# Two message stages of a four-layer graph network: an earlier exponential, earlier masks, a mask in PSUM, and one column per chunk moved from the scatter to the matrix sums

**Profiler page.** How to read it: one execution, slowest core, us unless ns; L and a number is a source line. 1 busy time by engine, 2 the same in 40 slices (tenths; PEclk the granted TensorE clock), 3 DMA queues, 4 the chain that set the end, 5 groups by cost and what they waited for, 6 DMA issues and landing times. The chain is left out here.

```text
span 24659.6 us, 360590 instructions
## 1 busy us (share of the span) xinstructions
PE 16181.2 (66%) x101303; PEld 11996.9 (49%) x101306; DVE 16508.2 (67%) x41461; ACT 4085.6 (17%) x8782; POOL 17282.8 (70%) x17318
## 2 busy tenths in 40 slices
PE   4211110366666636888874599999999946999993
PEld 3201110265555524555553355555555525777773
DVE  7679986288887825666663477777777754666664
ACT  0000000122222211111111111111111101222221
POOL 5777777577777756666662777777777765777774
PEclk8555555555555557888885799999999976999996
DMA  3211111011111101111111111111111120111112
GB/s 100 92 32 44 44 39 33 16 32 32 31 32 32 31 13 24 24 24 24 23 29 63 20 20 20 20 20 20 20 19 20 20 79 19 27 27 27 28 28 81
DMA packets 987740, 818.50 MB, mean 33 GB/s; under 512 B 576094, under 2 KB 891774, under 8 KB 978176
## 3 DMA queue, kind: packets, MB, share of 16 engines
q0 software_dynamic: 553728, 188.15, 6.1%
q1 hardware_dynamic: 340872, 293.56, 4.3%
q10 hardware_dynamic: 93024, 335.59, 3.5%
HBM read 418.06 MB, written 397.89 MB: 33 GB/s over the span
## 5 line engine op out<-in xcount | busy, mean ns | idle before, releaser
L1533 POOL DMA_INDIRECT msgs<-msg_msg,msg_pos x5000 | 4986.9, 997 | 2242.3 <-issue 1447.6
L1785 POOL DMA_INDIRECT sheaf_got<-table,sheaf_idx x3125 | 3299.2, 1056 | 952.7 <-issue 952.7
L1427 PE MATMUL sheaf_dps<-sheaf_dhotq,sheaf_dleft 128*128 x21000 | 3827.6, 340 | 0.0
L994 POOL DMA_INDIRECT gat_got<-table,gat_idx x3125 | 2963.1, 948 | 954.2 <-issue 952.1
L1427 PE MATMUL msg_dps<-msg_dhotq,msg_dleft 128*128 x15000 | 3002.9, 359 | 0.0
L1427 PEld LDWEIGHTS sheaf_dps<-sheaf_dhotq,sheaf_dleft 128*128 x21000 | 2107.9, 101 | 1501.7 <-issue 244.1
L1005 POOL DMA_INDIRECT ring<-table,src_all x2325 | 2216.6, 953 | 732.4 <-issue 708.0
L1336 PE MATMUL place_look_ps<-place_nexts,place_hot_at 98*128 98x128 f32 x5250 | 1716.5, 465 | 1160.8 <-DVE place_same L1241 976.1
L1605 PE MATMUL msg_fps<-ident,msg_outer 128*128 128x128 f32 x9375 | 1704.6, 296 | 953.3 <-ACT msg_flip L1659 919.2
L1659 ACT COPY msg_flip<-msg_fps 128x384 f32<-128x384 f32 (+1 forms) x3000 | 1473.0, 491 | 5020.6 <-PE msg_fps L1605 5015.2
L1427 PEld LDWEIGHTS msg_dps<-msg_dhotq,msg_dleft 128*128 x15000 | 1605.2, 111 | 1126.0 <-issue 376.5
(11 more groups left out here) (466 smaller groups left out, 29167.9 us busy)
## 6 DMA issues: line engine op xcount, KB each, us to landing
msg_ex<-ex SPq DMA_DIRECT2D x250, 400.0 KB
gat_sums<-gat_acc ACTq DMA_DIRECT2D x125, 675.0 KB, 3.1
msgs<-msg_msg,msg_pos POOLq DMA_INDIRECT x5000
tail_m<-msgs SPq DMA_DIRECT2D x21, 3000.0 KB
src_sums<-tail_acc ACTq DMA_DIRECT2D x21, 3000.0 KB, 16.6
gat_sums<-gat_acc ACTq DMA_DIRECT2D x125, 425.0 KB, 2.5
ring<-table,src_all POOLq DMA_INDIRECT x3125
ex<-zeros ACTq DMA_DIRECT2D x25, 2000.0 KB
```

Of the source, the lines that this page charges most:

```text
L994: pool.indirect_dma_start(got[b][:, j, :], None, table, bass.IndirectOffsetOnAxis(idx[b][:, j:j + 1], 0)).then_inc(gathered[b], 16)
L1427: last = pe.matmul(self.acc[:, n, 0:self.BQ], left, hot_q, start=False, stop=False, skip_group_check=True)
L1533: pool.indirect_dma_start(msgs, bass.IndirectOffsetOnAxis(pos[b][:, j:j + 1], 0), msg[b][:, j, :], None).then_inc(scattered[b], 16)
L1785: pool.indirect_dma_start(got[b][:, j, :], None, table3, bass.IndirectOffsetOnAxis(idx[b][:, j:j + 1], 0)).then_inc(gathered[b], 16)
```

**Starting point.**

- time, median of 3 runs: 24690.48 us (24659.93 to 24719.64)
- span of the profiled execution: 24659.6 us
- busy share of the span: POOL 70%, DVE 67%, PE 66%, ACT 17%
- scatters of the two message stages: 5000 (2375 and 2625), 997 ns each in the mean
- idle time between them that waited for nothing shown: 1447.6 us at 4721 of them
- first scatter of layer 1, last of layer 1, last of layer 3: 9379.9, 12916.8 and 24285.8 us
- products of the direct sums: 15000 in layers 1 and 3 at 359 ns, 21000 in layer 2 at 340 ns

**Reference program.**

```python
def layer1(node_features, edge_attr_e3nn, ...):          # edge_index = [src, dst]
    x_j = node_features[dst]
    m = einsum('ei,ej,ijh->eh', x_j, edge_attr_8, W_msg_tp) * norm_msg_tp
    m = silu(m)
    m = m @ W_msg_lin * norm_lin
    agg = segment_sum(m, src, n_nodes)
    ...

def layer3(node_features, edge_features_16, ...):
    edge_mats = (edge_features @ kernel + bias).reshape(-1, 16, 16)
    transformed = einsum('eij,ej->ei', edge_mats, node_features[dst])
    return segment_sum(transformed, src, n_nodes)

x = layernorm(x + layer(x, ...))                          # after each of the four layers
```

**Patch.** In `DirectSums`, `vector` becomes `keys` (key parts, the narrow mask `hot8`, the wide masks `hot_q`) and `shares` (the three parts of the message and their products with `hot8`); a semaphore `lefted` counts the finished shares, and TensorE waits for it once a chunk. In the two message stages `hot8` lies in the unused end of a PSUM bank, as float32, instead of in SBUF as bf16. In layer 1 the argument of the exponential (`ask1`) is written by a step of its own ahead of the rest (`finish1`): for the first half at the very start of a turn, for the second half before the masks. The masks now come between the finishes of the two halves, and the second half of chunk `now` is multiplied out after both. In layer 1 one column more goes to the direct sums (18 scattered, 7 summed), in layer 3 too (20 and 5). The stages of layer 2 have the split of `vector` alone.

```diff
-CP_1, CP_2, CP_3 = 19, 11, 21
+CP_1, CP_2, CP_3 = 18, 11, 20
...
-                self.hot8 = sb(f"{name}_dhot8", [P, CD, 8], BF16, ctx)
+                self.hot8 = sb(f"{name}_dhot8", [P, CD, 8], BF16, ctx)[:, :, :] if hot8 is None else hot8
...
-            def vector(self, dve, i, b, turn, first, msg):
+            def keys(self, dve, i, b, turn, first):
+
                 ch = self.chain
                 ch.begin(i)
                 if not (first and b < self.depth):
                     dve.wait_ge(self.used, self.cd * (i + 1 - self.depth))
...
+                if not (first and b == 0):
+                    dve.wait_ge(self.lefted, i)
...
+                for t in range(self.cd):
+                    dve.tensor_scalar(hot_q[:, t, :], iota_q[:, :], self.q[:, t:t + 1], None, ALU.is_equal
+                                      ).then_inc(self.hot, 1)
+
+            def shares(self, dve, i, b, msg):
+
+                ch = self.chain
+                left = self.left[:, b]
+                ch.link(dve.tensor_copy(self.pieces[:, 0, :, :], msg[:, self.cp:CW, :]))
...
-                for t in range(self.cd):
-                    dve.tensor_scalar(hot_q[:, t, :], iota_q[:, :], self.q[:, t:t + 1], None, ALU.is_equal
-                                      ).then_inc(self.hot, 1)
+                last.then_inc(self.lefted, 1)
...
+            def tensor_ready(self, pe, i):
+                pe.wait_ge(self.lefted, i + 1)
...
+                hot8 = own_ps[:, CW * D:CW * D + (CW - cp) * 8].rearrange("p (t k) -> p t k", k=8)
+                sums = DirectSums(name, cp, ctx, hot8)
...
+                    def ask_half(i, b, turn, first, h):
+                        dve.wait_ge(multiplied, G * i + 4 * h + 4)
+                        if not (first and b == 0):
+                            dve.wait_ge(done, 2 * i + h - 1)
+                        ask(dve, prod_of(h), work[h], asked)
...
                     def both(now, before):
+                        if before and exponential:
+                            ask_half(*before, 0)
                         if now:
                             spread_own(*now)
-                        for h in range(2):
-                            if now:
-                                multiply(*now, h)
-                            if before:
-                                post(*before, h)
+                            multiply(*now, 0)
                         if before:
-                            sums.vector(dve, *before, msg[before[1]])
+                            finish_half(*before, 0)
+                            if exponential:
+                                ask_half(*before, 1)
+                            sums.keys(dve, *before)
+                            finish_half(*before, 1)
+                        if now:
+                            multiply(*now, 1)
+                        if before:
+                            dve.wait_ge(done, 2 * before[0] + 2)
+                            sums.shares(dve, before[0], before[1], msg[before[1]])
...
-            def finish1(dve, ch, i, msg, prod, work, own, asked, said):
-
+            def ask1(dve, prod, work, asked):
                 dve.tensor_scalar(work[:, :, :], prod, -norm_msg, TOP_EXP, ALU.mult, ALU.min).then_inc(asked, 1)
-                dve.wait_ge(said, i + 1)
+
+            def finish1(dve, ch, msg, prod, work, own):
```

More of the change, by code:

```diff
@@ L1350, in gnn_kernel, with __init__ @@
         class DirectSums:
-            def __init__(self, name, cp, ctx):
+            def __init__(self, name, cp, ctx, hot8=None):
                 self.cp, self.cd, depth = cp, CW - cp, 2
@@ L1372, in __init__ @@
                 self.key_in = [sem(f"{name}_dkey_in{b}") for b in range(2)]
-                self.steps, self.keyed, self.hot, self.used, self.zero_set, self.let_in = (
-                    sem(f"{name}_d{n}") for n in ("steps", "keyed", "hot", "used", "zero_set", "let_in"))
+                self.steps, self.keyed, self.hot, self.lefted, self.used, self.zero_set, self.let_in = (
+                    sem(f"{name}_d{n}") for n in ("steps", "keyed", "hot", "lefted", "used", "zero_set", "let_in"))
             def load(self, sp, i, b, first):
@@ L1390, in vector @@
                     dve.wait_ge(self.used, self.cd * (i + 1 - self.depth))
-                left, hot_q = self.left[:, b], self.hot_q[:, b]
+                if not (first and b == 0):
+                    dve.wait_ge(self.lefted, i)
+                hot_q = self.hot_q[:, b]
                 dve.wait_ge(self.key_in[b], 16 * turn + 16)
@@ L1396, in vector @@
                 ch.add(dve.tensor_copy(self.q[:, :], self.part[:, 0, :]))
-                ch.add(dve.tensor_copy(self.pieces[:, 0, :, :], msg[:, self.cp:CW, :]))
                 ch.link(dve.tensor_copy(self.k8[:, :], self.part[:, 1, :]))
-                ch.add(dve.tensor_tensor(self.hot8[:, :, :], iota_8[:, :].unsqueeze(1).to_broadcast([P, self.cd, 8]),
+                ch.add(dve.tensor_tensor(self.hot8, iota_8[:, :].unsqueeze(1).to_broadcast([P, self.cd, 8]),
                                          self.k8[:, :].unsqueeze(2).to_broadcast([P, self.cd, 8]), ALU.is_equal))
+                for t in range(self.cd):
[5 more added lines that the diff above has]
+                ch.link(dve.tensor_copy(self.pieces[:, 0, :, :], msg[:, self.cp:CW, :]))
                 ch.link(dve.tensor_tensor(self.rest[:, :, :], msg[:, self.cp:CW, :], self.pieces[:, 0, :, :], ALU.subtract))
@@ L1406, in vector @@
                                              self.pieces[:, s_, :, :].unsqueeze(2).to_broadcast([P, self.cd, 8, D]),
-                                             self.hot8[:, :, :].unsqueeze(3).to_broadcast([P, self.cd, 8, D]), ALU.mult)
-                    ch.add(last)
-                for t in range(self.cd):
-                    dve.tensor_scalar(hot_q[:, t, :], iota_q[:, :], self.q[:, t:t + 1], None, ALU.is_equal
-                                      ).then_inc(self.hot, 1)
+                                             self.hot8.unsqueeze(3).to_broadcast([P, self.cd, 8, D]), ALU.mult)
+                last.then_inc(self.lefted, 1)
             def tensor_start(self, pe):
@@ L1466, in both_sums, with messages @@
             ch.link(dve.tensor_tensor(seg[:, :, :], seg[:, :, :], settled["sums"][:, :, :], ALU.add))
-        def messages(name, attr, fills, outer_of, weights, finish, cp, exponential=False):
+        def messages(name, attr, fills, outer_of, weights, ask, finish, cp):
             de = attr.shape[1]
             lots = len(weights)
+            exponential = ask is not None
             attr_v, ex_v = edges(attr), edges(ex32)
@@ L1490, in messages @@
                 first_row = sb(f"{name}_first", [P, EXW], F32, ctx)
-                sums = DirectSums(name, cp, ctx)
                 flip_ps = ctx.enter_context(nc.psum_tensor(f"{name}_fps", [P, 512], F32))
@@ L1544, in _, with prod_of, finish_half @@
                     sums.vector_start(dve)
-                    def post(i, b, turn, first, h):
+                    def prod_of(h):
+                        lo, hi = parts[h]
+                        return msg_ps[h][:, 0:(hi - lo) * D].rearrange("p (t f) -> p t f", f=D)
+                    def ask_half(i, b, turn, first, h):
[3 more added lines that the diff above has]
+                        ask(dve, prod_of(h), work[h], asked)
+                    def finish_half(i, b, turn, first, h):
                         lo, hi = parts[h]
@@ L1551, in post @@
                                 dve.wait_ge(scattered[b], 16 * cp * turn)
[L1552 to L1556, removed]
+                                dve.wait_ge(sums.lefted, i - 1)
+                        if exponential:
+                            dve.wait_ge(said, 2 * i + h + 1)
+                        else:
+                            dve.wait_ge(multiplied, G * i + 4 * h + 4)
+                        finish(dve, ch, msg[b][:, lo:hi, :], prod_of(h), work[h],
+                               bias[b][:, lo:hi, :] if bias else None).then_inc(done, 1)
                     def spread_own(i, b, turn, first):
@@ L1627, in body @@
                     def body(i, r, first):
+                        if not isinstance(i, int) or i > 1:
+                            sums.tensor_ready(pe, i - 2)
                         pe.wait_ge(outered, 2 * i + 1)
@@ L1646, in _ @@
                     for i in (NCH - 2, NCH - 1):
+                        sums.tensor_ready(pe, i)
                         sums.tensor(pe, i, i % 2, 0, sums.cd)
@@ L1864, in post @@
                         dve.wait_ge(sent, i + 1)
-                        sums.vector(dve, i, b, turn, first, msg[b])
+                        sums.keys(dve, i, b, turn, first)
+                        sums.shares(dve, i, b, msg[b])
                     run_turns_late(dve, NCH, pre, post)
@@ L2193, in finish1 @@
                                                 in1=work[:, :, :].rearrange("p t f -> p (t f)"), op0=ALU.mult, op1=ALU.mult)
```

(6 more changed lines are left out.)

**Predicted.** It took a circle of waits to pace layer 1 and TensorE to limit layer 3. Layer 1's -475 us and layer 3's +150, layer 2 unchanged, gave 325 us less: 24365 us, range 24150 to 24580.

**Effect.** The kernel now needs 1.7% more time.

The changed kernel takes 25115.27 us (median of 4 runs, 25109.44 to 25125.77) beside 24676.30 us of the kernel before on the same chip (median of 4 runs, one more than in the table above): a ratio of 1.017, 95% interval 1.0151 to 1.019. It is slower, by 439 us: well beyond the spread of the runs, though under 2%.

What follows compares the result with a forecast made beforehand.

Steps and rivals of the forecast that it cites:

- a circle of waits: Layer 1: late-asked exponential stalls ScalarE 7.3 us, TensorE 5.2 us a chunk; asking earlier wins 3.8 us, 475 us in all.
- TensorE's need: Layer 1 after the change: 28.4 - 5.2 - about 1.5 + 2.1, 23.8 us a chunk.
- the end of the lower clock: Layer 1, TensorE: about 1.5 us a chunk saved once its wait for the exponential nearly goes.
- slowed scatters and waits: Layer 1, GpSimd: about 1 us a chunk on top of 18 scatters of 1.27 us, 22.9 us.
- Layer 1's seventh column: Layer 1, TensorE: one more directly summed column adds 2.1 us a chunk.
- Layer 3: this step: Layer 3, TensorE the limit: fifth column adds 2.15 us a chunk, 270 us, partly absorbed by waits and lower clock: 150 us.
- The strongest way to the other side: Layer 1's masks hold VectorE, only 125 us won; layer 3 pays 395 us: 24960 us; chance of slower 0.07.
- a later outer product: Layer 3, in the slower case: 1 us more a chunk beside the whole column, 395 us together.

**Why the prediction was wrong.**

**Main cause.** The prediction had 24365 us: 475 us won in layer 1 and 150 us lost in layer 3. The kernel became slower, 25115.27 us beside 24676.30, because in layer 3 TensorE ran half of the time at its lower clock once a fifth direct column (a column that TensorE sums itself, 12 products) was put beside the fourth. The granted clock of the stage fell from 0.95 to 0.75, and a chunk took 37.8 us instead of 29.1, 1096 us in all; layer 1 gave 648 us back. The change with the columns of before (19 and 6, 21 and 4) took 24065.65 us, 2.1% less than the kernel before beside it, with 28.4 us a chunk in layer 3 at a clock of 0.97. The kernel before with only the new columns took 37.7 us a chunk there. It is not the amount of work. The same five columns cut into thirds of 4 products and laid between the half groups (a half group is one turn, ScalarE's copy of it and a share of the small products) ran at a clock of 1.00 and 26.5 us a chunk, 23673.31 us in all, and four columns moved so that two stand together ran at 0.69 and 37.4 us.

**The mechanism.** In layer 3 TensorE turns a half group, waits for ScalarE's copy out of the only PSUM bank for turns, multiplies, and turns the next; between two direct columns such half groups leave it thinly used, with waits of at most 0.7 us. The trace shows the clock falling within these thin stretches to 1.2 of 2.4 GHz and coming back behind a direct column that was done at the lower level, 12 products in 4.08 us instead of 2.15. The Trainium skill describes a fall of this kind in another kernel ("TensorE: Matmul & The Clock Gate", the section "A second HAM failure mode: psum-queue depth-cycling"): there TensorE is idle for short times between groups of products, so often that its clock swings between the two levels. This trace agrees as to the swing, with waits of at most 0.7 us at a clock of 0.75. That the short waits alone bring it about is not borne out: the new order with the columns of before has 2.3 us of them a chunk at a clock of 0.97, the slow kernel 1.9 us.

**Layer 1: right in mechanism, too small.** The prediction said that the exponential, asked for at the start of the turn, would end a circle of waits and win 3.8 us a chunk, 475 us. It won 5.2 us, 648 us. ScalarE's wait for its argument fell from 7.3 to 2.0 us a chunk, TensorE's of 5.2 us is gone, and the clock rose from 0.86 to 1.00. Two terms were mis-sized. TensorE's need was put at 23.8 us, with 1.5 us for the end of the lower clock; TensorE was busy 23.0 us a chunk before with six columns and 22.4 after with seven, so at 2.15 us a column the clock gave back about 2.7 us (an estimate from these busy times). And GpSimd, which then set the pace, was given about 1 us of slowed scatters and waits on top of its 18 scatters of 1.27 us, 22.9 us; the chunk took 23.1.

**Layer 1's seventh column.** It was entered as 2.1 us more for TensorE. In the old order it did cost: the kernel before with the new columns alone took 29.5 us a chunk instead of 28.3, in one run. In the new order it paid, 24.3 us with six summed columns and 23.1 with seven, as the scatter that it takes away was what ended last.

**Layer 3: this step failed.** The prediction took the fifth column as 2.15 us at the upper clock, 270 us in all, and let a part of it fall into waits and stretches of lower clock: 150 us. The stage lost 1096 us; as the new order alone made it 81 us faster, the column itself cost 1177 us, 9.4 us a chunk. The price was read from one row at 2.15 us. The lower clock, which the rows before already showed (0.95 in this stage, 0.86 in layer 1, and there two columns in 5.44 us instead of 4.14), was counted as slack that would swallow a part of the column; that the column's place could lower the clock of the whole stage was put at nothing. It was put beside another one, behind group 6 (of groups 0 to 7), where it shortened no thin stretch.

**The strongest way to the other side** was named with a time near the measured one, 24960 us, but with another mechanism: VectorE held up by the masks, so that layer 1 wins only 1 us a chunk, and layer 3 paying 395 us for the column and a later outer product. The nearness is luck, as both parts were off: layer 1 won 5.2 us a chunk and layer 3 lost 1096 us. VectorE did wait for TensorE's direct sums before the masks, 17 us a chunk, yet not this wait made layer 3 slow: with the order alone it was still 9 us and the kernel was faster than before. The waits of layer 3 show TensorE waiting for ScalarE's copies alone, never for VectorE. That the mask in PSUM did anything by itself was not tried apart from the order.

**What stays open.** The thin stretches of layer 3 are equally long with the four columns of before and with the five of the change, seven half groups at the start of a chunk and then four and four. From 21000 to 23400 us, with four columns in the new order, 60 of the 84 columns behind seven half groups and 166 of the 168 behind four were done at the upper clock throughout; with five columns none of 63 behind seven were. So the length of a stretch does not decide alone, and neither do the waits in it; what exactly decides on the fall, no run here settles. Spreading the five columns one by one (34.0 us a chunk at 0.85) and adding a product to each half group (35.7 us at 0.84) both brought back only a part.

**What to carry to other kernels.**

Where a stage's granted clock is below 1.00, price an added piece of TensorE work at both clock levels, and ask where it is put: here the time of the stage depended on the arrangement, 28.4 or 37.4 us a chunk with the same four columns. Where dense products and groups that wait for copies share TensorE, try cutting the dense ones small and laying them between the others: here a chunk with the same 60 products took 37.8 us in whole columns and 26.5 us in thirds. When one change holds a good part and a bad one, the time by stage in the two traces separates them before any run is spent.

**What the runs showed of the hardware that was not expected.**

TensorE ran at a clock of 0.75 with no wait longer than 0.7 us, while the records show it 95% busy; such waits are in the stage at 0.97 too. Products whose results nobody reads made a stage faster (37.8 to 35.7 us a chunk, one run), and the clock moved by moving equal work: 0.97 and 0.69 with the same four columns.
